# GpSimd's long additions and multiplies of an attention step, moved behind the last decay level

**Profiler page.** The page is one execution under the profiler, slowest core; times in us unless marked ns, Lnnn a source line. Parts: engine busy times, 40 slices in busy tenths (PEclk is TensorE's granted clock), DMA queues, the critical chain, the costliest instruction groups (busy, mean ns, idle before and its releaser), DMA issues.

```text
span 480.0 us, 8756 instructions; the slowest of 8 cores (473.7 to 480.0 us)
## 1 busy us (share of the span) xinstructions
PE 370.4 (77%) x3089; PEld 241.0 (50%) x3089; DVE 381.3 (79%) x715; ACT 277.2 (58%) x602; POOL 201.4 (42%) x282
## 2 busy tenths in 40 slices
PE   0646696777775667999988879686589699999966
PEld 0333272363554534666645645353255456666643
DVE  2177959979896798999998897784599898999861
ACT  2031151351625867888879755866766966775541
POOL 2083303723202355687767443432333432653320
PEclk9955977975987789999999979659889989999997
DMA  7650000000000000000000000000000000000000
GB/s 204 100 167 2 1 1 1 1 1 2 1 3 0 0 1 2 1 2 1 0 2 3 0 1 1 1 1 0 1 1 2 22 1 23 25 23 23 23 23 23
DMA packets 9614, 8.31 MB, mean 17 GB/s; under 512 B 1873, under 2 KB 9314, under 8 KB 9570
## 3 DMA queue, kind: packets, MB, share of 16 engines
q1 hardware_dynamic: 9570, 7.74, 6.2%
HBM read 5.64 MB, written 2.10 MB: 16 GB/s over the span
## 4 chain that ended last, share of the span: by engine, by line
PE 26%; ACT 10%; issue 8%; DVE 3%; POOL 3%; POOLq 0%; ACTq 0%; DVEq 0%
PE banks L1196 13%; PE banks L1243 8%; ACT f_xT L1297 2%; PE banks L1256 1%; ACT L1389 1%; POOL f_t L1134 1%; PE banks L1179 1%; ACT L1326 1%; PE banks L1190 1%; PE banks L1281 1%; DVE f_s_conv L1567 1%; ACT f_unused L1332 1%; PE banks L1182 1%; ACT f_silu L1326 1%; ACT w_rows L1391 1%
## 5 line engine op out<-in xcount | busy, mean ns | idle before, releaser
L1134 POOL TENSOR_TENSOR f_t<-f_t,f_inverse 128x960 f32<-128x960 f32 (+2 forms) x38 | 60.5, 1592 | 89.5 <-DVE f_inverse L1556 89.4
L1196 PE MATMUL banks<-gateT,f_xT 128*128 128x192 f16 (+1 forms) x384 | 72.7, 339 | 30.7 <-ACT f_xT L1297 30.7
L1196 PE MATMUL banks<-upT,f_xT 128*128 128x512 f16 (+1 forms) x384 | 68.1, 317 | 0.0
L1196 PEld LDWEIGHTS banks<-gateT,f_xT 128*128 128x128 f16 x384 | 35.6, 104 | 59.9 <-ACT f_xT L1297 36.2
L1526 DVE SCALAR_TENSOR_TENSOR f_total<-f_magic,f_t 128x960 f32<-128x960 f32 (+2 forms) x38 | 39.3, 1034 | 24.2 <-ACT f_magic L1307 23.9
L1196 PEld LDWEIGHTS banks<-upT,f_xT 128*128 128x128 f16 x384 | 33.7, 100 | 17.2 <-issue 0.2
L1499 DVE TENSOR_REDUCE f_scale<-f_t 128x60 f32<-128x960 f32 (+2 forms) x38 | 37.6, 990 | 4.8 <-ACT f_t L1338 1.9
L1541 DVE SCALAR_TENSOR_TENSOR f_on_grid<-f_magic,f_total 128x960 f16<-128x960 f32 (+2 forms) x38 | 38.0, 999 | 0.6
L1307 ACT ACTIVATE f_magic<-f_t 128x960 f32<-128x960 f32 (+2 forms) x38 | 33.2, 873 | 1.8 <-POOL f_t L1134 1.4
L1179 PE MATMUL banks<-ident,f_parts 128*128 128x128 f16 x320 | 29.6, 225 | 5.5 <-ACT f_hT L1302 2.9
L1491 DVE SCALAR_TENSOR_TENSOR f_t<-banks,units,f_silu 128x704 f32<-128x704 f32 x32 | 28.1, 877 | 7.1 <-ACT f_silu L1326 7.0
(11 more groups left out here) (191 smaller groups left out, 897.3 us busy)
## 6 DMA issues: line engine op xcount, KB each, us to landing
x_res<-L_attn_a_x SPq DMA_DIRECT2D x4, 512.0 KB, 7.5
out<-x_res SPq DMA_DIRECT2D x8, 256.0 KB, 2.1
w_rows<-L_ffn_w_down SPq DMA_DIRECT2D x1, 704.0 KB, 16.7
w_rows<-L_ffn_w_gate SPq DMA_DIRECT2D x1, 640.0 KB, 7.4
w_rows<-L_ffn_w_up SPq DMA_DIRECT2D x1, 640.0 KB, 15.3
w_qkg<-L_attn_a_Wq SPq DMA_DIRECT2D x1, 128.0 KB, 4.0
w_qkg<-L_attn_a_Wk SPq DMA_DIRECT2D x1, 128.0 KB, 4.0
w_qkg<-L_attn_a_Wg SPq DMA_DIRECT2D x1, 128.0 KB, 3.9
```

The lines of the kernel that those rows point to most:

```text
L1134: nc.gpsimd.tensor_tensor(t, t, broadcast(inverse[:, blocks].unsqueeze(2), [P, count, QBLOCK]), ALU.mult).then_inc(t_ready, 1)
L1196: last = nc.tensor.matmul(out[:, first:end], xT[:, n % 2, c], w[:, side, wc, first:end], start=j == 0, stop=j == len(passes) - 1)
```

**Timings so far.**

| | before |
|---|---|
| time, median of 3 (lowest to highest) | 481.93 us (480.99 to 483.3) |
| the profiled execution: its own time | 481.79 us |
| span of its slowest core; of all cores | 480.0 us; 473.7 to 480.0 us |
| busy in the span: TensorE, VectorE | 370.4 us (77%), 381.3 us (79%) |
| busy in the span: ScalarE, GpSimd | 277.2 us (58%), 201.4 us (42%) |
| VectorE busy in 36 to 64, 64 to 98, 98 to 130 us | 24.05, 28.44, 27.23 us |
| GpSimd busy in the same stretches | 9.05, 14.66, 11.16 us |

**Task.**

```python
def _gla(x, Wq, bq, ..., gamma, beta):        # x is the layer norm of the input
    q = x @ Wq + bq; k = x @ Wk + bk; v = x @ Wv + bv
    g = jax.nn.sigmoid(x @ Wg + bg)
    def step(state, qkvg):
        qt, kt, vt, gt = qkvg
        state = gt[:, :, None] * state + kt[:, :, None] * vt[:, None, :]
        return (state, jnp.einsum('bs,bst->bt', qt, state))
    ...
    y = x + out @ Wo + bo
    return (y - mu) * jax.lax.rsqrt(var + EPS) * gamma + beta
x = x + _gla(_layernorm(x), ...)

def fp4_quant_dequant(x):                     # of the weights too, in blocks of 16
    scale = jnp.maximum(jnp.max(jnp.abs(xb), axis=-1, keepdims=True) / 6.0, 1e-12)
    idx = jnp.searchsorted(_MID, jnp.abs(xb / scale))
    return (_GRID[idx] * jnp.sign(xb) * scale).reshape(shape)
```

**Change tried.** GpSimd's operations of a step are put in another order. Before, the additions of beta and bo came first, the multiplication by gamma after the small operations, and the weight multiplication last. Now the small operations come first; then GpSimd waits until the decays of the step's eight levels are done (the count of `decay_ready`), and then come the addition of bo, the weight multiplication, the multiplication by gamma and the addition of beta. The additions of beta for groups 0 to 3 are done in steps 0, 1, 3 and 4 instead of 0, 1, 2 and 3. In step 0 there are no levels, and the wait is left out.

```diff
@@ -405,6 +405,7 @@
 
 
     MULTIPLY_STEP, MAGNITUDE_STEP, ROUND_STEP = [0, 1, 2], [1, 2, 3], [1, 2, 3]
+    BETA_STEP = [0, 1, 3, 4]
 
     def rounds_at(k, place):
         if (k, place) not in turn_places:
@@ -452,19 +453,15 @@
         nc.gpsimd.memset(scoresT[:], 0.0).then_inc(constants, 1)
         pool.wait_ge(constants, 4)
 
+        def add_beta(n):
+            pool.wait_ge(norm_ready, n + 1)
+            xn = x_res[:, bass.ds(n * T, T), :]
+            nc.gpsimd.tensor_tensor(xn, xn, broadcast(beta_all[:].unsqueeze(1), [P, T, D]),
+                                    ALU.add).then_inc(beta_ready, 1)
+
         def step(k, p, parts=ALL):
             if k == 0:
                 pool.wait_ge(biases_in, BIASES)
-            if live(k, groups):
-
-                pool.wait_ge(norm_ready, k + 1)
-                xk = x_res[:, bass.ds(k * T, T), :]
-                nc.gpsimd.tensor_tensor(xk, xk, broadcast(beta_all[:].unsqueeze(1), [P, T, D]),
-                                        ALU.add).then_inc(beta_ready, 1)
-                if k >= 2:
-                    pool.wait_ge(y_ready, k - 1)
-                nc.gpsimd.tensor_tensor(residual[:, p], norm[:], broadcast(bo_all[:].unsqueeze(1), [P, T, D]),
-                                        ALU.add).then_inc(bo_ready, 1)
             if 1 in parts and live(k - 2, groups):
 
                 n = k - 2
@@ -490,6 +487,17 @@
                 nc.gpsimd.tensor_tensor(rstd, rstd, minus_half[:], ALU.pow).then_inc(x_rstd_ready, 1)
                 pool.wait_ge(x_rstd_ready, k + 2)
                 nc.gpsimd.tensor_tensor(shift, shift, rstd, ALU.mult).then_inc(x_shift_ready, 1)
+            if live(k - 1, groups):
+
+                pool.wait_ge(decay_ready, STEPS * k)
+            if live(k, groups):
+                pool.wait_ge(norm_ready, k + 1)
+                if k >= 2:
+                    pool.wait_ge(y_ready, k - 1)
+                nc.gpsimd.tensor_tensor(residual[:, p], norm[:], broadcast(bo_all[:].unsqueeze(1), [P, T, D]),
+                                        ALU.add).then_inc(bo_ready, 1)
+            if k in MULTIPLY_STEP:
+                quantizer.multiply_on_pool(pool, MULTIPLY_STEP.index(k))
             if 2 in parts and live(k - 2, groups):
 
                 if k == 2:
@@ -497,8 +505,8 @@
                 pool.wait_ge(z_ready, k - 1)
                 nc.gpsimd.tensor_tensor(y[:], y[:], broadcast(gamma_all[:].unsqueeze(1), [P, T, D]),
                                         ALU.mult).then_inc(scaled_ready, 1)
-            if k in MULTIPLY_STEP:
-                quantizer.multiply_on_pool(pool, MULTIPLY_STEP.index(k))
+            if k in BETA_STEP:
+                add_beta(BETA_STEP.index(k))
 
         return step
```

**After the run.** New time over old: 0.9637, so faster.

| | before | after |
|---|---|---|
| time, median (lowest to highest) | 481.87 us (480.99 to 483.3) | 464.97 us (461.64 to 466.45) |
| ratio, 95% interval | | 0.9637 (0.9579 to 0.9695) |
| the profiled execution: its own time | 481.79 us | 461.64 us |
| span of its slowest core | 480.0 us | 459.8 us |
| busy: TensorE, VectorE, GpSimd | 370.4, 381.3, 201.4 us | 362.7, 366.3, 199.8 us |

A forecast was written before the change was run, and what follows sets the result against it. The prediction saw the attention steps bound by a TensorE-VectorE ping-pong that GpSimd's long operations stall. Stalls of 15.7 us less 1.8 of overhangs gave about 13.9, taken as 13: 469 us, range 465 to 475.

The forecast's parts named there:

- which work goes behind the last level unharmed: Gap behind the last level: VectorE's operations there read PSUM or one stream, so GpSimd's long operations would not hold them.
- The case for a slower kernel: Diagonal sum and state update held too, about 5 us in each of four steps, ending near 488 us; chance 0.03.
- step 4 hides its two operations: End of step 4: GpSimd's moved work would be done just before the layers need it.
- the stalls of step 1: Step 1's levels: one stall of 2.1 us at the first levels and one of 2.1 at level six would go.
- a stall at the last level counted in part: Last levels, TensorE busy with products for v: 3.2 of 4.5 us count in step 2, 0.9 in step 3.
- the overhangs: Three long operations, 7.4 to 7.9 us, outlast the gap before the next first decay: 0.3 us step 2, 1.5 step 3.
- TensorE's clock, put at nothing: Attention steps: the prediction's sum held only stalls and overhangs, with no term for TensorE's granted clock.
- waits that might appear in a stall's place: Attention steps: part of the 13.9 us saving may turn into other waits, so 13 was taken.

**Why the kernel became faster, and where the prediction was right and wrong.**

**The main cause, shown.** The kernel went from 481.9 to 465.0 us because GpSimd's long additions and multiplications, 2.35 to 2.8 us each, no longer run beside the decay levels of the attention, where VectorE and TensorE wait for each other in turn; in the changed kernel they run behind a step's last level. A VectorE multiplication with both inputs in SBUF stood still for as long as a GpSimd instruction that reads SBUF ran: 2.32 us for a product of totals that takes 0.18. Three runs close the case. With the long operations cut to one column the old order took 457.8 us and the new order 457.9, so nothing else in the new order counts. With 2.3 us of fills that only write SBUF in their place, in the old order, it took 459.6 us and no level was held. And the new order without its wait for the last level took 483.0 us: without the wait there is no gain. The Trainium skill states the rule ("SBUF — State Buffer", section "Who interferes with whom"): a VectorE instruction with two SBUF inputs contends with a GpSimd instruction that reads SBUF, not with one that only writes it. By the same page of the Trainium skill (section "Summary: rules for kernel authors") the one that issues second is blocked until the first finishes. The rows agree on each point: a product took 2.3 us beside an addition, and its own 0.15 beside fills, and 0.71 us, where 0.18 is its own, when the additions were cut into quarters (469.7 us in the old order).

**Right: which work goes behind the last level unharmed.** The prediction said that the mask, the diagonal sum, the bv addition and the state update would not be held, since they read PSUM or a single stream. They took 0.95, 1.50, 0.68 and 1.49 us beside GpSimd's long operations; before, with GpSimd idle, the diagonal sum took 1.46, bv 0.68 and the state update 1.50. The case for a slower kernel, these being held for 5 us a step, did not come about. That step 4 hides its two operations was right too: GpSimd ended them at 137.45 us and next worked at 138.05, when ScalarE's result came.

**Right in size on the mean: the stalls of step 1.** Two stalls, 4.2 us together, were forecast to go there, and its levels shortened by 4.1 us on the mean of the cores (25.9 to 21.8). On the profiled core it was only 2.0: TensorE's clock was 0.64 in step 1's levels, and where the last but one level had been held by GpSimd, the last one now waited 2.13 us for TensorE, whose products for v took 2.08 us there instead of 1.16.

**Wrong: a stall at the last level counted in part.** The prediction let 3.2 of 4.5 us count in step 2, and 0.9 of 2.1 in step 3, because TensorE is busy with the products for v there. But VectorE's mask and diagonal sum come right behind the last product, and the next step waits for those. From the last level's first multiplication to the mask it took 5.36 us before and 1.04 after in step 2 (4.3 saved), and 2.96 and 1.12 in step 3 (1.8 saved). Forecast were 4.1 us for the two, measured 6.1. With the gamma multiplication alone put back beside the last level, a product there was held for 2.2 us, and the kernel took 469.4 us, 4.5 more.

**Wrong: the overhangs.** The three long operations of a step start at its last level's end and can reach past the next step's first decay. Forecast were 0.3 us behind step 2 and 1.5 behind step 3. Measured were 1.0 us at the first decay after each of the three gaps (from a step's mask to the next step's first decay), 3.0 instead of 1.8. The prediction took gaps of 7.6 us behind steps 1 and 2 as given, but that is their length on a core at the slow clock (7.7 us at 0.56); at the full one they are 6.0 and 6.2, while the three operations take 7.0 to 7.2. Behind step 3 they took 7.0 us and not the 7.4 or more reckoned with, so the overhang there came out shorter.

**The step that failed most: TensorE's clock, put at nothing.** With the last level and the overhangs mended the sum over steps 1, 2 and 3 is 4.2 + 7.7 + 5.8, less 3.0 for the overhangs, 14.7 us. The stretch from step 1's first decay to step 4's mask became 18.6 us shorter on the mean of the cores. The prediction's sum has no term for the clock that TensorE is granted. The other 3.9 us are a remainder, and it lies where the clock rose: about 0.5 in the gap behind step 1 (clock 0.74 before, 0.94 after, means of the cores), 1.5 in the gap behind step 2 (0.56 and 1.00) and 1.5 in step 3's levels (0.80 and 0.99). The same two projection matmuls of step 3, before and after:

```profile
112.75 2.08 PE L559 MATMUL banks<-normT,w_qkg 128*128 128x512 f32 x2
92.99 1.12 PE L567 MATMUL banks<-normT,w_qkg 128*128 128x512 f32 x2
```

The gap behind step 2 held no GpSimd work before and still became 1.4 us shorter on this core. What the slow clock costs is shown: with the long operations cut to one column, in the new order, the same gap took 7.8 us on a core at 0.78 and 6.2 on one at 1.00, with nothing held on either. That the holds bring the slow clock is less firm. Behind the 4.5 us of holds at step 2's last level all eight cores were slow, and none after the change; but without any hold two of eight were slow there all the same, and behind step 3's single hold of 2.1 us none was. No run held the clock fixed.

So the forecast had what is held, by what, and what is not, and undersized the gain: 13.9 us by its sum, 14.7 with its two wrong terms mended, 18.6 measured on the mean core. It also took 0.9 us off for waits that might appear in a stall's place, and on the mean none did. That the time came out only 0.03 us below the range's end of 465 is in part luck: the slowest core kept 16.9 us of the gain by the medians.

**What to carry to other kernels.**

Ahead of placing an elementwise operation on GpSimd, look at what VectorE runs beside it: here instructions with two SBUF inputs stood still for what was left of it, and ones that read PSUM or a single stream did not. In a ping-pong between two engines place long GpSimd operations beside the second kind, with an explicit wait if program order doesn't do it, and if they can't be moved, cut them: quarters gave 12 of the 17 us. And look at TensorE's granted clock in the stretch behind a stall before taking its length as given: the gap that was 7.7 us long at 0.55 was 6.2 at 1.00.

**What the hardware showed that I had not expected.**

- Long GpSimd operations in a row hold one VectorE operation each, not one in all: in step 1 of the order without the wait, three in a row made products of 0.15 us take 2.31, 2.32 and 2.29 us. The trace of before had it already, and the prediction's sum used it: two in a row at step 2's last level made two products take 2.30 and 2.54 us.
- The hold goes the other way too. A GpSimd operation on four columns took 1.66 us instead of 0.20, in the changed kernel (below) and in the one before, beside a VectorE operation with two SBUF inputs:

```profile
97.52 1.62 DVE L222 SCALAR_TENSOR_TENSOR w_t<-w_magic,w_t 128x1408 f32<-128x1408 f32 x1
97.54 1.66 POOL L472 TENSOR_TENSOR y_shift<-y_mv,minus_one 128x4 f32<-128x4 f32 x1
```
- A held VectorE operation of 0.15 us is charged to VectorE as busy time: its 381.3 us before contained these holds, and it is 366.3 after for the same instructions.
